# A fused cross-attention and mixture-of-experts kernel: setup work of the first turn at other places, and second-layer waits by expert

## What was changed

The change has three parts, all in the order of work and its waits; no arithmetic is added or removed.

- In the first turn: the split of the router's rows (`rows_r`) stands behind the eighth slot of row maxima and no longer in `FIRST`; the bias replicas (`bias_rep`) stand behind `split_ab` and no longer at the end of `FIRST`; of the four pieces of `w_n`, the second goes from ahead of `nx_hi` to behind `nx_lo`, the third from behind `ct_hi` to behind `nx_lo`, and the fourth behind `exp2`.
- The six t2 transposes are evacuated from PSUM by ScalarE (a Copy activation), not by VectorE, and have a semaphore of their own, `t2_ev`; waits on `setup_ev` that counted them go through `evacuated`.
- In the second layer, the first tile waits for the chunks of `hs` of one expert at a time and no longer for all 14 before its first product. The other tiles make the third expert and the gate first (one bank), then the first two experts (the other bank), and `pe_l2` is signalled for each bank. `combine` takes the gate, the two bias terms and the third expert's term before it waits for the other bank.

```diff
--- before.py
+++ after.py
@@ -215,6 +215,7 @@
         const_ok, setup_mm, setup_hi, setup_ev = sem("const_ok"), sem("setup_mm"), sem("setup_hi"), sem("setup_ev")
         cond_step, setup_dve, setup_act, ab_saved = sem("cond_step"), sem("setup_dve"), sem("setup_act"), sem("ab_saved")
         neg_ok, neg_in = sem("neg_ok"), sem("neg_in")
+        t2_ev = sem("t2_ev")
         kst_first, qst_first = sem("kst_first"), sem("qst_first")
         bv_ok, vs_ok, ab_ok, r_hi, r_lo = sem("bv_ok"), sem("vs_ok"), sem("ab_ok"), sem("r_hi"), sem("r_lo")
 
@@ -250,6 +251,13 @@
         W2_END = len(units)
         units += [("be", e, None) for e in range(E)]
         UNITS = len(units)
+
+        def evacuated(eng, n):
+            moved = [k for k in range(n) if units[k][0] == "t2"]
+            eng.wait_ge(setup_ev, MEMSETS + n - len(moved))
+            if moved:
+                eng.wait_ge(t2_ev, len(moved))
+
         hi_count = {}
         for n, u in enumerate(units):
             if u[0] in ("a", "ev", "w2"):
@@ -272,10 +280,9 @@
                  ("split", 0), ("split", 1), "trc", "tr1", ("un", 3), ("ue", 1), ("ue", 2), "par", "bv", ("mod_c", 0), ("mod_c", 1),
                  "c_hi", "mod_c_lo", ("mod_x", 0), ("mod_x", 1), "x_hi", "x_lo", ("ue", 3), "kv", "kv_hi", "kv_lo", "stk",
                  ("un", 4), ("un", 5), ("ue", 4), ("ue", 5), ("q", 0), ("q", 1), ("q_ev", 0), ("q_ev", 1),
-                 ("q_hi", 0), ("q_hi", 1), "q_lo", "stq", "res", ("un", 6), "ctr", ("un", 7), ("ue", 6), "ct_hi", "ct_lo", "rows_r", ("un", 8),
+                 ("q_hi", 0), ("q_hi", 1), "q_lo", "stq", "res", ("un", 6), "ctr", ("un", 7), ("ue", 6), "ct_hi", "ct_lo", ("un", 8),
                  ("ue", 7), "g", ("un", 9), "g_hi", "g_lo", ("ue", 8), ("un", 10), ("ue", 9), ("load", 0, 1), ("un", 11), ("ue", 10),
-                 ("split", 2), ("un", 12), ("ue", 11), ("un", 13), ("ue", 12), ("split", 3), ("un", 14), ("ue", 13), ("ue", 14),
-                 "bias_rep"]
+                 ("split", 2), ("un", 12), ("ue", 11), ("un", 13), ("ue", 12), ("split", 3), ("un", 14), ("ue", 13), ("ue", 14)]
 
         def turn_order(back, ahead):
             order = []
@@ -320,7 +327,7 @@
 
 
             if not back:
-                add("vs_next")
+                add("vs_next", "rows_r")
             add("x_hi", "x_lo", "mod_c_lo", at=1)
             hidden_unit(("hid", 9), ("th", 8), ("si", 8))
             add("mt", "mt_hi")
@@ -334,7 +341,7 @@
             add(("q_ev", 1), at=1)
             score(2, 3)
             if not back:
-                add("split_ab")
+                add("split_ab", "bias_rep")
             hidden_unit(("hh", 9), ("hl", 9), ("route", 1), ("hid", 10))
             add(("q_hi", 0), at=1)
             score(4, 5)
@@ -380,18 +387,21 @@
             hidden_unit(("l2", 0))
             add(*vw[3][:2], ("ln2x", 0), vw[3][2], ("wp", 1), ("x1", 1), ("ln2s", 1), *vw[4], *vw[5], ("ln2x", 1), *vw[6], *vw[7], "tr2")
             if not back:
-                add(("split", PLAIN), ("split", PLAIN + 1))
+                add(("split", PLAIN))
             add("stk", "stq", at=1)
 
             hidden_unit(("base", 0), ("gate", 0), ("out", 0), ("l2", 1))
-            add("nx_hi", "nx_lo", "sc2")
+            add("nx_hi", "nx_lo")
+            if not back:
+                add(("split", PLAIN + 1), ("split", PLAIN + 2))
+            add("sc2")
             add(("base", 1), ("gate", 1), ("out", 1), at=-1)
             add("ctr", "ct_hi", at=1)
-            if not back:
-                add(("split", PLAIN + 2), ("split", PLAIN + 3))
             add("max2")
             add("ct_lo", at=1)
             add("exp2")
+            if not back:
+                add(("split", PLAIN + 3))
             add("res", at=1)
             add("w2")
             hidden_unit(("l2", 2), ("base", 2))
@@ -628,7 +638,7 @@
             def h_lo(j, m):
                 due(pool, a_hh, j, HC, m + 1)
                 if m == 0:
-                    due(pool, pe_l2, j - 1, TT, TT)
+                    due(pool, pe_l2, j - 1, 2 * TT, 2 * TT)
                 nc.gpsimd.tensor_tensor(hs[:, 1, m, :], h32[:, m % 2, :], hs[:, 0, m, :], ALU.subtract).then_inc(g_hl, 1)
 
             def final_add(j, t):
@@ -666,9 +676,11 @@
 
             def unit_hi(j, n):
                 kind, arg, bank = *units[n][0:2], unit_bank(n)
-                if n in hi_count:
+                if n in hi_count or kind == "t2":
                     act.wait_ge(setup_mm, n + 1)
-                if kind == "a":
+                if kind == "t2":
+                    act.activation(units[n][2], bank[:, :], ACT.Copy).then_inc(t2_ev, 1)
+                elif kind == "a":
                     act.activation(w_a[:, 0, :, :], bank[:, :].rearrange("p (k c) -> p k c", k=KD), ACT.Copy, scale=SW)\
                        .then_inc(setup_hi, 1)
                 elif kind == "ev":
@@ -837,7 +849,7 @@
             def hidden_hi(j, m):
                 due(act, d_h, j, HC, m + 1)
                 if m == 0:
-                    due(act, pe_l2, j - 1, TT, TT)
+                    due(act, pe_l2, j - 1, 2 * TT, 2 * TT)
                 act.activation(hs[:, 0, m, :], h32[:, m % 2, :], ACT.Copy).then_inc(a_hh, 1)
 
             def bias_base(j, t):
@@ -920,6 +932,8 @@
                 kind, arg, dst, bank = *units[n], unit_bank(n)
                 if kind == "ss":
                     dve.wait_ge(ld_cols, LD_COLS)
+                elif kind == "t2":
+                    return
                 elif kind == "ab" and arg == 0:
                     dve.wait_ge(ld_small, LD_SMALL)
                 dve.wait_ge(setup_mm, n + 1)
@@ -927,8 +941,6 @@
                     dve.wait_ge(setup_hi, hi_count[n])
                 if kind == "t1":
                     nc.vector.tensor_copy(dst, bank[:, :].rearrange("p (k c) -> p k c", k=KD)).then_inc(setup_ev, 1)
-                elif kind == "t2":
-                    nc.vector.tensor_copy(dst, bank[:, :]).then_inc(setup_ev, 1)
                 elif kind == "a":
                     nc.vector.scalar_tensor_tensor(w_a[:, 1, :, :], bank[:, :].rearrange("p (k c) -> p k c", k=KD), SW,
                                                    w_a[:, 0, :, :], ALU.mult, ALU.subtract).then_inc(setup_ev, 1)
@@ -960,7 +972,7 @@
                 nc.vector.tensor_scalar(bv_bc[:, :], bv_bc[:, :], SW, None, ALU.mult).then_inc(bv_ok, 1)
 
             def split_ab(j, u):
-                dve.wait_ge(setup_ev, MEMSETS + AB_END)
+                evacuated(dve, AB_END)
                 nc.vector.tensor_scalar(ab[:, 0, :], abias[:, :], SH, None, ALU.mult).then_inc(ab_ok, 1)
                 dve.wait_ge(ab_ok, 1)
                 nc.vector.scalar_tensor_tensor(ab[:, 1, :], abias[:, :], SH, ab[:, 0, :], ALU.mult, ALU.subtract)\
@@ -1140,13 +1152,15 @@
 
             def combine(j, t):
                 a, b = (HB, SB)[t % 2]
-                due(dve, pe_l2, j, TT, t + 1)
+                due(dve, pe_l2, j, 2 * TT, 2 * t + (2 if t == 0 else 1))
                 due(dve, g_out, *((j, TT, t) if t else (j - 1, TT, TT)))
                 nc.vector.scalar_tensor_tensor(gp[:, :], b[:, D:2 * D], SL2, bg2_bc[:, :], ALU.mult, ALU.add).then_inc(d_gp, 1)
                 due(dve, a_base, j, TT, t + 1)
                 terms = [(be_bc[:, 1, :], prh[:, t, 1:2]), (be_bc[:, 2, :], prh[:, t, 2:3]),
-                         (a[:, 0:D], prs[:, t, 0:1]), (a[:, D:2 * D], prs[:, t, 1:2]), (b[:, 0:D], prs[:, t, 2:3])]
+                         (b[:, 0:D], prs[:, t, 2:3]), (a[:, 0:D], prs[:, t, 0:1]), (a[:, D:2 * D], prs[:, t, 1:2])]
                 for n, (value, weight) in enumerate(terms):
+                    if n == 3:
+                        due(dve, pe_l2, j, 2 * TT, 2 * t + 2)
                     if n:
                         due(dve, d_acc, j, 5 * TT, 5 * t + n)
                     elif t:
@@ -1178,7 +1192,7 @@
             def unit(j, n):
                 kind, arg, bank = *units[n][0:2], unit_bank(n)
                 if n >= FIRST_UNITS:
-                    pe.wait_ge(setup_ev, MEMSETS + n - 1)
+                    evacuated(pe, n - 1)
                 elif n >= 4:
                     pe.wait_ge(setup_ev, MEMSETS + n - 3)
                 if kind == "t1":
@@ -1211,7 +1225,7 @@
                     mm = product(bank[:, 0:hi - lo],
                                  [(wvT[:, k, m * P:(m + 1) * P], st_ev[:, k, lo:hi]) for k in range(KD)])
                 elif kind == "w2":
-                    pe.wait_ge(setup_ev, MEMSETS + T2_END)
+                    evacuated(pe, T2_END)
                     pe.wait_ge(ld_ow, 16)
                     for i in range(2):
                         mm = product(bank[:, i * D:(i + 1) * D],
@@ -1417,7 +1431,7 @@
                 bank, cut = HB[m % 2], slice(m * P, (m + 1) * P)
                 if m == 0 and j == 0:
                     pe.wait_ge(setup_dve, len(plain))
-                    pe.wait_ge(setup_ev, MEMSETS + len(units))
+                    evacuated(pe, UNITS)
```

(29 more changed lines are left out.)

## The computation

```python
# x (32, 256, 256), ctx (32, 120, 256), cond (32, 256)
# block 1: cross-attention, 16 heads of 16
xq, xkv = ada_ln(x, cond, Wss_q, bss_q), ada_ln(ctx, cond, Wss_kv, bss_kv)
q, (k, v) = xq @ Wq + bq, split(xkv @ Wkv + bkv)
x = x + softmax(q k^T / 4) v @ Wp + bp
# block 2: evidence, router, 3 experts of 512, gate
nx = layernorm(x) * gamma + beta
evidence = softmax((nx @ Wq2) (ctx @ Wk2)^T / 16) @ (ctx @ Wv2)
combined = concat(nx, evidence, cond)
probs = softmax(combined @ router_W + router_b)             # 3
h = silu(combined @ e_w1 + e_b1)                            # 3 experts x 512
expert_out = h @ e_w2 + e_b2
routed = sum(expert_out * probs)
g = sigmoid(silu(combined @ gate_w1 + gate_b1) @ gate_w2 + gate_b2)
out = x + g * (routed @ out_w + out_b)
```

## The kernel as it stood

| | before |
|---|---|
| median of 3 runs | 1439.15 us (1438.07 to 1439.37) |
| profiled execution | 1438.93 us, span 1437.1 us, mean granted clock 0.991 |
| TensorE busy | 1373.9 us (96%) |
| VectorE busy | 1078.3 us (75%) |
| ScalarE busy | 823.2 us (57%) |
| GpSimd busy | 489.5 us (34%) |
| chain that ended last | PE 73%, DVE 14%, issue 7%, ACT 4% |

### One profiled run, no edit

How to read it: one execution, slowest core, us unless ns; L and a number is a source line. 1 busy time by engine, 2 the same in 40 slices (tenths; PEclk the granted TensorE clock), 3 DMA queues, 4 the chain that set the end, 5 groups by cost and what they waited for, 6 DMA issues and landing times.

```text
span 1437.1 us, 29049 instructions
## 1 busy us (share of the span) xinstructions
PE 1373.9 (96%) x10618; PEld 965.0 (67%) x10618; DVE 1078.3 (75%) x2292; ACT 823.2 (57%) x1675; POOL 489.5 (34%) x551
## 2 busy tenths in 40 slices
PE   6897999999999999999999999999999999998996
PEld 5455586776768677676867667676766767675665
DVE  5876687877868778787878778787877878785754
ACT  4454837566573756657374655738466574844542
POOL 6212325242432424243242424324242423423232
PEclk9998999999999999999999999999999999999999
DMA  9221020110202011010201101020111102010000
GB/s 296 48 72 45 8 53 19 34 40 14 59 9 54 17 34 41 18 54 9 66 5 34 41 22 49 11 64 5 35 39 27 44 11 64 5 34 19 2 16 15
DMA packets 67038, 55.06 MB, mean 38 GB/s; under 512 B 26832, under 2 KB 63312, under 8 KB 66896
## 3 DMA queue, kind: packets, MB, share of 16 engines
q1 hardware_dynamic: 52032, 35.32, 10.0%
q10 hardware_dynamic: 13072, 13.11, 3.1%
q0 software_dynamic: 1792, 4.78, 1.1%
HBM read 23.84 MB, written 8.62 MB: 23 GB/s over the span
## 4 chain that ended last, share of the span: by engine, by line
PE 73%; DVE 14%; issue 7%; ACT 4%; POOL 1%; DMA 1%; SPq 0%; DVEq 0%; ACTq 0%; POOLq 0%
PE H L1173 31%; PE S L1173 18%; PE O L1173 6%; PE S L1336 4%; DVE h L1138 3%; PE M L1173 3%; PE DN L1173 3%; DVE mx L1022 3%; DVE acc L1154 3%; PE S L1314 2%; DVE vw L1061 2%; PE M L1344 2%; DVE stats L874 1%; PE DN L1344 1%; ACT vw L792 1%
## 5 line engine op out<-in xcount | busy, mean ns | idle before, releaser
L632 POOL TENSOR_TENSOR hs<-h,hs 128x512 f16<-128x512 f32 x224 | 259.2, 1157 | 365.0 <-ACT hs L841 363.6
L1173 PE MATMUL H<-nx,w_n 128*128 128x512 f16 x1344 | 330.0, 382 | 3.6 <-DVE h L1138 3.5
L1173 PEld LDWEIGHTS H<-nx,w_n 128*128 128x128 f16 x1344 | 125.8, 98 | 126.8 <-DVE h L1138 10.1
L1138 DVE SCALAR_TENSOR_TENSOR h<-h,H 128x512 f32<-128x512 f32 x224 | 152.2, 679 | 76.5 <-ACT h L835 76.5
L841 ACT ACTIVATE hs<-h 128x512 f16<-128x512 f32 x224 | 141.2, 630 | 107.5 <-DVE h L1138 106.1
L1022 DVE TENSOR_REDUCE mx<-S 128x4 f32<-128x480 f32 x256 | 155.5, 649 | 52.2 <-PE S L1314 52.1
L1173 PE MATMUL H<-wt,vw 121*128 121x256 f16 x1344 | 184.7, 273 | 0.0
L1173 PEld LDWEIGHTS H<-wt,vw 121*128 121x128 f16 x1344 | 131.3, 98 | 65.1 <-issue 1.1
L1173 PE MATMUL S<-w_ev,ct 128*120 128x512 f16 (+1 forms) x768 | 161.5, 356 | 11.2 <-ACT probs L772 7.8
L772 ACT ACTIVATE probs<-S 120x512 f32<-120x512 f32 x256 | 143.9, 596 | 35.0 <-PE S L1336 33.0
L637 POOL TENSOR_TENSOR x1k<-gp,x1k 128x256 f32<-128x256 f32 x64 | 61.2, 956 | 299.8 <-DVE gp L1159 299.8
(11 more groups left out here) (213 smaller groups left out, 2184.6 us busy)
## 6 DMA issues: line engine op xcount, KB each, us to landing
qst<-feat SPq DMA_DIRECT2D x186, 64.0 KB, 2.0
xin<-in_x ACTq DMA_DIRECT2D x16, 512.0 KB, 4.3
out<-x1k SPq DMA_DIRECT2D x16, 512.0 KB, 2.9
kst<-kvx SPq DMA_DIRECT2D x372, 15.0 KB, 1.8
cin<-in_ctx ACTq DMA_DIRECT2D x16, 240.0 KB, 4.8
hs<-in_L_xcond_e_w POOLq DMA_DIRECT2D x4, 512.0 KB, 10.0
qst<-mth SPq DMA_DIRECT2D x16, 128.0 KB, 3.0
probs<-in_L_xcond_e_w SPq DMA_DIRECT2D x3, 512.0 KB, 10.2
```

The source lines that it names most:

```text
L632: nc.gpsimd.tensor_tensor(hs[:, 1, m, :], h32[:, m % 2, :], hs[:, 0, m, :], ALU.subtract).then_inc(g_hl, 1)
L1138: nc.vector.scalar_tensor_tensor(h32[:, m % 2, :], h32[:, m % 2, :], 1.0, HB[m % 2][:, :], ALU.add, ALU.mult)\
L1173: mm = nc.tensor.matmul(bank, lhsT, rhs, start=first and n == 0, stop=last and n == len(pairs) - 1)
```

## Measured

The edit saved 0.82% of the run time.

| | before | after |
|---|---|---|
| median | 1438.64 us (4 runs, 1438.07 to 1439.37) | 1426.7 us (4 runs, 1425.22 to 1428.83) |
| ratio | | 0.9918, 95% interval 0.9903 to 0.9934 |
| profiled execution | 1438.93 us, span 1437.1 us | 1428.83 us, span 1427.0 us |
| TensorE busy | 1373.9 us | 1373.1 us |
| VectorE busy | 1078.3 us | 1072.3 us |

The change takes 11.9 us off, against 13.65 us forecast, and lies in the range. The profiled execution of after is the longest of its four, so its trace shows somewhat less than the medians do.

The account below looks back on a forecast made before the run. TensorE runs without gaps for most of the span, so only its waits at both ends can be won: 6.0 + 4.0 + 4.0 = 14.0 us, a little kept back, giving 1425.5 us, between 1421.0 and 1430.0.

Parts of the forecast that it names:

- The last second layer: End of the span: one wait per expert removes TensorE's wait for GpSimd's last low part, 3.3 us.
- steady turns: Turns between the start and end of the span: no such gaps, so nothing counted.
- The slow matmuls behind that gap: End of the span: 36 matmuls took 5.77 us against 4.09 us; half of this excess saved, 0.8 us.
- The last sums: Last tile: gate, base terms and third expert's term run under the two remaining experts, saving 1.9 us.
- The first turn's end: Middle of the first turn: maxima no longer wait behind two weight pieces; 4.13 + 1.2 - 1.3 = 4.0 us.
- The start: First turn's start: waits for VectorE's copies, 2.8 us, and behind router rows, 1.2 us, go; moved jobs cost little.
- The strongest rival: VectorE stands early in a tile's sums, 0.8 us in each of 16 turns: about 1445 us; slower 0.02.

## Afterwards

### Why the prediction of 1425.5 us was near, and which of its steps failed

**Main cause of the 11.9 us.** The time comes from two places, and neither is the start of the first turn. At the end of the span TensorE no longer stands 3.30 us before the last second layer, and the matmuls behind that gap run at full clock: the second layer's new waits and order, put alone on the kernel before, took 6.5 us off (ratio 0.9957, 0.9941 to 0.9972). At the end of the first turn the maxima of the scores no longer stand behind two weight pieces on VectorE: the new places of the four weight pieces alone took 3.9 us off (0.9968, 0.9957 to 0.9980). The start part (ScalarE's evacuation of the transposes, router rows and bias replicas moved) alone changed nothing (1.0008, 0.9999 to 1.0016). The three add up to 9.0 us (6.5 + 3.85 - 1.3); the remaining 2.9 us are less than these intervals together leave open, and no interaction is shown.

**The last second layer: right.** The forecast said that the wait for all fourteen chunks of `hs` costs TensorE 3.30 us at the end of the span, and that experts one and two cover it. It won 3.46 us. In steady turns there was nothing to win: before the change, none of TensorE's waits between 182 and 1400 us was for GpSimd's low part, and all steady turns together moved by 0.5 us.

**The slow matmuls behind that gap: right in kind, too small.** The first 36 matmuls behind the gap took 5.77 us, with a granted clock of 0.72 from 1409.4 to 1415.6 us (the last numbers of the row are clock, DMA share and GB/s).

```profile
1409.40:1415.60 6.20, 6.19 (x42) 4.93 (x43) 0.00 (x0) 0.00 (x0) 0.00 (x0) 0.72 0.01 3
```

Without the gap they took 4.09 us, at 1.00. The forecast counted half of the difference, 0.8 us; all 1.68 us came. The Trainium skill, page "TensorE: Matmul & The Clock Gate", section "What's actually happening", says that a gate grants the matmul array either 1.2 or 2.4 GHz by how busy it has recently been; these rows agree.

**The last sums: mis-sized, 0.68 us and not 1.9.** The forecast let the gate term, the bias terms and the third expert's sum run under the last two experts. That needs VectorE to be free to start the tile when TensorE signals it. It wasn't: the gate's buffer is single, and VectorE writes it again only after ScalarE's tanh, five sums, the product and GpSimd's final add of the tile before. That loop takes 4.34 us a tile (the gate terms of the last two tiles start at 1415.13 and 1419.47). Before the change VectorE waited for TensorE at each tile, and TensorE's 4.58 us a tile hid the loop. Now the first tile's gate is still made last, so its gate term starts at 1406.46, and three rounds of 4.34 us lead from there to 1419.47, though the last tile's gate is ready at 1416.74 + 0.82 = 1417.56: the last gate term stands 1.9 us. With two gate buffers added, the time from the last matmul to the last product fell from 2.71 to 1.50 us, which confirms it.

**The first turn's end: right in kind, its size met with the clock's help.** Maxima that waited for two weight pieces start right behind the scores. The forecast added up 1.2 us for scores that start earlier and 4.13 us for the maxima, less 1.3 us for the small piece ahead of the softmax weights, 4.0 us in all. In the trace of the full change, counted from the second be unit (a setup product ahead of the scores), these three are 0.95, 3.50 and 1.12 us, so the order is worth 3.3 us. Two more gains came from TensorE's clock: the 24 matmuls of the scores took 1.46 us and not 2.64 us, and the four transposes of the softmax weights 0.66 us and not 1.11 us. With 0.02 us elsewhere that makes the 4.98 us measured. With the bias replicas put back at their old place the 24 matmuls took 2.64 us again, the stretch gained 4.0 us (0.5 of them in the transposes), and then the first hidden chunk ran at full speed: its first six matmuls took 1.45 us and not 2.72. So the order gives 3.3 to 3.5 us, and the clock gives the rest, at one place or at another.

**The start: the step that failed.** The forecast counted 2.8 us for the waits behind VectorE's copies of the transposes and 1.2 us for the wait behind the router rows, 4.0 us in all, and said that both moved jobs (router rows and bias replicas) cost little where they go. The trace of the full change has 0.16 us of these 4.0 us left at the second be unit. The first half held: with ScalarE's evacuation alone the kernel took 2.6 us less (0.9979, 0.9970 to 0.9989). The second half did not: with the two moves as well it took 1.3 us more than before, within the interval of no change. The trace of the full change shows where it went:

- The router rows now stand on VectorE directly ahead of the low part of the next keys, which TensorE waits for: 2.11 us and not 0.52 us. Two tiny subtractions (128x6) lead to 1.61 us there, one of 0.10 and one of 1.60 us, and the long one ends as GpSimd's subtraction ends (69.37 and 69.35 us).

```profile
67.23 2.12 POOL L627 TENSOR_TENSOR feat<-x,feat 128x1024 f16<-128x1024 f32 x1 [11.50 <-ACT feat L723]
...
67.76 1.61 DVE L985 TENSOR_TENSOR gk<-st_r,gk 128x6 f16<-128x6 f32 x2
...
69.29 0.64 DVE L990 TENSOR_TENSOR kvx<-kv,kvx 128x480 f16<-128x480 f32 x1
```

  At the old place the two took 3.33 us from 36.34, up to 39.67, and GpSimd's addition ended at 39.63. So the job met GpSimd at both places. The Trainium skill, page "SBUF — State Buffer", section "Who interferes with whom", says that a VectorE instruction with two SBUF inputs contends with a GpSimd instruction that reads SBUF. The end at 69.37 beside GpSimd's at 69.35 fits it. Three other readings fit it less plainly: the first tiny subtraction took 0.10 us inside the same GpSimd operation; at the old place the long one began at 36.4 us, ahead of GpSimd's addition (37.27 us); and in the kernel before, VectorE's subtraction for `kvx` ran in 0.59 us inside GpSimd's subtraction, which took 3.15 us and not 2.12. No run took GpSimd's work away, so the sharing is argued from these coincidences, while the 2.11 us wait is measured. That it belongs to the router rows is shown: it stayed with only the bias replicas put back, and was 0.53 us with ScalarE's evacuation alone.
- The bias replicas (1.25 us) stand on VectorE ahead of the low part of a w2 unit. TensorE's wait for it was 1.63 us, and 0.46 us with the replicas put back. The forecast gave no row for its "cost little": the trace of before shows VectorE busy just ahead of that place, with the split of the `ab` rows running 2.02 us up to 81.29.
- The clock charged for the gaps as well: in the full change's trace the eight matmuls behind the second wait took 3.54 us against 1.99 us, at a granted clock of 0.59 from 81 to 85 us. With the start part alone it fell behind the first wait instead.

```profile
81.47 3.54 PE L1187 MATMUL H<-acc,hs 128*128 128x256 f32 x8 [1.63 <-DVE w L952]
```

**The clock's share is not fixed to one gap.** The same 2.11 us wait was followed by two groups of 12 matmuls that took 1.40 and 1.47 us in the full change, 1.40 and 2.71 us with the start part alone, and 2.51 and 2.08 us with the second gate buffer added, a kernel whose first turn up to there has the order of the full change. In that last trace the matmuls behind the 1.63 us wait were slow too (3.21 us). The Trainium skill, page "TensorE: Matmul & The Clock Gate", section "What's actually happening", says that the number of slow matmuls at a kernel's start varies between runs of one kernel; these traces are of different kernels and lie in the middle of the work, so they fit it but do not show it. It is one likely reason why the runs of one kernel lie up to 4.5 us apart here. The mean granted clock of each run points the same way: the four runs of the full change have 0.993, 0.994, 0.996 and 0.996 at 1428.83, 1427.97, 1425.43 and 1425.22 us. No run isolates it.

**Why the sum was near all the same.** The start came 3.8 us short and the last sums 1.2 us; against that stand 1.0 us more at the first turn's end (0.67 us less by the order, 1.65 us more by the clock and the rest), 0.9 us more for the matmuls behind the last gap, 0.2 us more for the gap itself and 0.5 us in steady turns. So 14.0 us became 11.5 us in the traces (10.1 us, and 1.4 us by which this execution began later), beside 11.9 us in the medians. Misses of both signs made the total look better than its steps. The strongest rival, VectorE standing in a tile's sums ahead of other work in every turn, is not seen: it counted 0.8 us lost in each of 16 turns, and steady turns gained 0.5 us in all.

### What to carry to other kernels

Moving a short job off a waiting engine's path only pays if its new place isn't ahead of the next thing that the busiest engine waits for; look at what stands behind it in the same queue and at what other engines do at that moment, not at its duration alone. When signals are given earlier, look for the loop that the slower pace had hidden, here one gate buffer with a round trip of 4.34 us under a pace of 4.58 us. A gap can cost more than its length, because the matmuls behind it may run at half clock: 1.68 us on top of 3.30 us here.

### What was not expected of the hardware

A subtraction of 128x6 elements on VectorE took 3.25 us in one place and 1.60 us in another, while its twin beside it took 0.17 and 0.10 us; both long ones ended within 0.04 us of an operation of GpSimd. And gaps of 2.11 and 1.63 us in otherwise busy stretches were each followed by a granted clock of 0.58 to 0.66 in some traces and of 1.00 in others (each a mean over a stretch of 3.5 to 7 us).
